# The first normalisation by groups, with a query product among the row transposes and the edges' bounds behind the third query product

## The chip, the cores and the metric

The kernel runs on one core of a Trainium2 chip. Its time is the device time of one execution in microseconds; the median of several executions is taken. TensorE (PE) multiplies and transposes, VectorE (DVE) and ScalarE (ACT) work on vectors, GpSimd (POOL) makes constants and gathers, and SyncE (SP) issues most transfers. Each engine takes its own instructions in order, and semaphores join them.

## What is computed

One layer of a graph network over 1250 nodes of 512 features: the rows are normalised, two branches (an expert graph network and a linear attention) are added to the input, the sum is normalised again and goes through a mixture of 16 experts. The change is in the beginning of the first half:

```python
edge_index = jnp.stack([src, dst])
xn = _layernorm(x, axis=-1)
x = x + _L0_gnn_ref(xn, ...gate_W, gate_b, Wl, bl, Wr..., edge_index) \
      + _L0_mix_ref(xn[None], w_qkv, w_out, b_out)[0]
x = x + _L0_ffn_ref(_layernorm(x, axis=-1)[None], ...)[0]

# in _L0_mix_ref:
qkv = x @ w_qkv
q, k, v = jnp.split(qkv, 3, axis=-1)
q = jax.nn.elu(q) + 1.0
# in _L0_gnn_ref:
gates = jax.nn.softmax(x @ gate_W + gate_b, axis=-1)
aggr = jax.ops.segment_sum(h[src], dst, num_segments=n) * inv_deg
```

The 21250 edges come sorted by `dst`.

## The kernel before

The 1250 rows stand in ten tiles of 128 rows (NT = 10), D = 512 in four blocks (KD = 4). Every engine's program is written out by hand, and its order there is the order of execution.

SP loads X in three groups of three tiles (X_TILES = 3) and a last tile, then the edges (e_raw), then WQKV (line 397), the weights of query, key and value; behind it come the fills of some buffers in memory.

VectorE normalises (`normalise`, line 1035): statistics of all ten tiles (line 1040), their aggregation, the variance plus epsilon (`var_done`), after ScalarE's square root (line 755, `std_done`) a chain of five small operations on ten columns, and the ten rows (line 1055, each adds to `xn_done`). A second function of the same work, `normalise_groups` (line 1001), goes by groups of three tiles: the variance of a group, then that of the next, then the rows of the first. Before the change only the second normalisation, at 828 us, uses it, with `deviation` on ScalarE for the roots.

TensorE transposes each tile in four blocks (line 1608) into the banks B[0] and B[1] in turn; ScalarE copies each to XT (line 759, `xt_done`). Then come the edges. VectorE has made the keys of the edges from their indices (lines 1062 to 1070, `edge_keys`); TensorE transposes them (lines 1615 to 1619, `edge_pe`); VectorE finds from them, for each window of 32 destination nodes, the tiles of edges in which it begins and ends (lines 1075 to 1090, `edge_bounds`); TensorE turns these bounds into one row (`window_bounds`, line 1632), and VectorE makes whole numbers of them (lines 1093 to 1096, `bounds_out`).

The query products are twelve (line 1653, through the helper `product`, line 1598): three chunks of some 428 nodes times four blocks of columns, in B[0] and B[1] in turn. For each ScalarE makes an exponential (lines 770 and 772, `q_exp`) and VectorE the feature (line 1102, `q_done`). On TensorE the order is: first query product, `window_bounds`, second query product, logits of the gate for tile 0, third query product, logits for tile 1, first pair of windows, fourth query product, and so on. A pair of windows (`window_pair`, line 1636) is twelve products of one-hot matrices; VectorE makes these (`hot_pair`, lines 1107 and 1108) and reads their place from the bounds. The first of these pairs stands behind the second query feature on VectorE. Behind the twelve query products come ten key and ten value products with further pairs of windows between them.

Of the kernel before, what the change touches and what calls it, by code (L numbers as in the profile page):

```python
# [26 lines left out]
P = 128  # L27
# [4 lines left out]
KD = D // P  # L32
# [51 lines left out]
def program(nc, x, src, dst, gate_w, gate_b, wl, bl, wr, w_qkv, w_out, b_out, ffn_gate, ffn_bias,  # L84
# [222 lines left out]
    def cols(n):  # L307
        return slice(n * P, (n + 1) * P)
# [442 lines left out]
    @block.scalar  # L751
    def _(act):

        act.wait_ge(S["var_done"], 1)
        act.activation(rstd[:, 1, :], rstd[:, 0, :], ACT.Sqrt).then_inc(S["std_done"], 1)
        act.preload_act_table(ACT.Exp)
        for i in range(NT):
            act.wait_ge(S["xt_pe"], i + 1)
            act.activation(XT[:, :, cols(i)], B[i % 2][:, :].rearrange("p (k n) -> p k n", k=KD),
                           ACT.Copy).then_inc(S["xt_done"], 1)  # L760

        def window_pair(p):
# [149 lines left out]
        for q in range(WB):  # L912
            act.wait_ge(S["prep_pe"], q + 1)
            dest = GUW[0][:, 0, :, cols(q)] if q < GU // P else DNW[0][:, 0, :, cols(q - GU // P)]
            act.activation(dest, bank4(PREP_BANKS[q % PRING]), ACT.Copy).then_inc(S["prep_h"], 1)
        def deviation(c):
            g = slice(c * X_TILES, min((c + 1) * X_TILES, NT))
            act.wait_ge(S["var_done"], c + 2)
            act.activation(rstd[:, 1, g], rstd[:, 0, g], ACT.Sqrt).then_inc(S["std_done"], 1)

        deviation(0)
        deviation(1)

        def logits_out(i):
            act.wait_ge(S["f_lg"], i + 1)
# [1 line left out]

        for i in range(NT):
            if i in (X_TILES, 2 * X_TILES):
                deviation(i // X_TILES + 1)  # L930
# [61 lines left out]
    def _(dve):  # L992
        done = [0]

        def link(ins):

            done[0] += 1
            ins.then_inc(S["chain"], 1)
            dve.wait_ge(S["chain"], done[0])

        def normalise_groups():

            groups = [range(t0, min(t0 + X_TILES, NT)) for t0 in range(0, NT, X_TILES)]

            def variance(c):
                dve.wait_ge(x_in[c], 32)
                g = slice(groups[c][0], groups[c][-1] + 1)
                for i in groups[c]:
                    last = dve.bn_stats(stats[:, i, :], X[:, i, :])
                link(last)  # L1010
                for i in groups[c]:
                    last = dve.bn_aggr(mv[:, i, :], stats[:, i, :])
                link(last)
                link(dve.tensor_scalar(rstd[:, 0, g], mv[:, g, 1], EPS, None, ALU.add))
                dve.sem_inc(S["var_done"], 1)

            def rows(c):
                g = slice(groups[c][0], groups[c][-1] + 1)
                dve.wait_ge(S["std_done"], c + 2)
                link(dve.reciprocal(rstd[:, 2, g], rstd[:, 1, g]))  # L1020
                link(dve.tensor_tensor(rstd[:, 3, g], rstd[:, 2, g], rstd[:, 2, g], ALU.mult))
                link(dve.tensor_tensor(rstd[:, 3, g], rstd[:, 3, g], rstd[:, 0, g], ALU.mult))
                link(dve.tensor_scalar(rstd[:, 3, g], rstd[:, 3, g], -0.5, 1.5, ALU.mult, ALU.add))
                link(dve.tensor_tensor(rstd[:, 3, g], rstd[:, 3, g], rstd[:, 2, g], ALU.mult))
                for i in groups[c]:
                    dve.tensor_scalar(XR[:, i, 0:D], X[:, i, :], mv[:, i, 0:1], rstd[:, 3, i:i + 1],
                                      ALU.subtract, ALU.mult).then_inc(S["xn_done"], 1)
# [7 lines left out]
        def normalise(dest):  # L1035

            for i in range(NT):
                if i % X_TILES == 0:
                    dve.wait_ge(x_in[i // X_TILES], 16)
                last = dve.bn_stats(stats[:, i, :], X[:, i, :])  # L1040
            link(last)
            for i in range(NT):
                last = dve.bn_aggr(mv[:, i, :], stats[:, i, :])
            link(last)
            link(dve.tensor_scalar(rstd[:, 0, :], mv[:, :, 1], EPS, None, ALU.add))
            dve.sem_inc(S["var_done"], 1)
            dve.wait_ge(S["std_done"], 1)
            link(dve.reciprocal(rstd[:, 2, :], rstd[:, 1, :]))

            link(dve.tensor_tensor(rstd[:, 3, :], rstd[:, 2, :], rstd[:, 2, :], ALU.mult))  # L1050
            link(dve.tensor_tensor(rstd[:, 3, :], rstd[:, 3, :], rstd[:, 0, :], ALU.mult))
            link(dve.tensor_scalar(rstd[:, 3, :], rstd[:, 3, :], -0.5, 1.5, ALU.mult, ALU.add))
            link(dve.tensor_tensor(rstd[:, 3, :], rstd[:, 3, :], rstd[:, 2, :], ALU.mult))
            for i in range(NT):
                dve.tensor_scalar(dest[:, i, 0:D], X[:, i, :], mv[:, i, 0:1], rstd[:, 3, i:i + 1],
                                  ALU.subtract, ALU.mult).then_inc(S["xn_done"], 1)

        normalise(XN)


        dve.wait_ge(S["edge_in"], 6 * 16)
# [7 lines left out]
        link(dve.tensor_reduce(e_mm[:, :, 0], e_f[:, :, 0, :], AX.X, ALU.min))  # L1069
        link(dve.tensor_reduce(e_mm[:, :, 1], e_f[:, :, 0, :], AX.X, ALU.max))  # L1070
        dve.sem_inc(S["edge_keys"], 1)
        dve.wait_ge(S["consts"], 1)
        dve.wait_ge(S["edge_pe"], 1)
        T = B[2][:, :].rearrange("p (g k t) -> p g k t", g=2, k=2)
# [25 lines left out]
        def feature(n, dest, e_tile, bank, exp_sem, done_sem):  # L1100
            dve.wait_ge(S[exp_sem], n + 1)
            dve.scalar_tensor_tensor(dest, bank, 0.0, e_tile, op0=ALU.max, op1=ALU.add).then_inc(S[done_sem], 1)

        def one_hots(slot, v, tile_col, window):

# [43 lines left out]
            link(dve.tensor_tensor(coef[:, :, :], M4[:, 0:NT, :], lg[:, :, 0:GE], ALU.mult))  # L1149

        for n in range(12):
            (c, w), j = CHUNKS[n // KD], n % KD
            feature(n, QT[:, j, c:c + w], expo[n % 2][:, 0:w], B[n % 2][:, 0:w], "q_exp", "q_done")
            if n == 1:
                hot_pair(0)
            if n in PAIR_AFTER_Q:
                hot_pair(PAIR_AFTER_Q[n] + 1)
# [263 lines left out]
            low_part(pair[1], pair[0], bank4(PREP_BANKS[q % PRING]), "prep_l")  # L1421
        dve.wait_ge(S["fgt_pe"], 1)
        dve.tensor_copy(fgT[:, :, :], B[2][:, 0:KD * NE].rearrange("p (k e) -> p k e", e=NE)).then_inc(S["fgt_done"], 1)
        normalise_groups()
        STEPS = 8

        def gates(n, c, shared=None):
# [159 lines left out]
    def _(pe):  # L1587
# [11 lines left out]
            return last  # L1599


        pe.wait_ge(S["consts"], 1)
        for i in range(NT):
            pe.wait_ge(S["xn_done"], i + 1)
            if i >= 2:
                pe.wait_ge(S["xt_done"], i - 1)
            for k in range(KD):
                last = pe.transpose(B[i % 2][:, cols(k)], XN[:, i, cols(k)], ident[:, :])
            last.then_inc(S["xt_pe"], 1)

        pe.wait_ge(S["edge_keys"], 1)
        pe.wait_ge(S["consts"], 1)
        T = B[2][:, :].rearrange("p (g k t) -> p g k t", g=2, k=2)
        for g, n in ((0, P), (1, ET - P)):
            pe.transpose(T[:, g, 0, 0:n], e_f[0:n, g, 3, :], ident[0:n, 0:n])
            pe.transpose(T[:, g, 1, 0:n], e_f[0:n, g, 1, :], ident[0:n, 0:n])
            for k in range(2):
                c = k * ET + g * P
                last = pe.matmul(B[3][0:NW, c:c + n], e_mm[0:n, g, k:k + 1].to_broadcast([n, NW]), ident[0:n, 0:n],
                                 start=True, stop=True)  # L1620
        last.then_inc(S["edge_pe"], 1)
# [7 lines left out]
        def window_bounds():  # L1629
            pe.wait_ge(S["edge_bounds"], 1)  # L1630
            for k in range(3):
                last = pe.matmul(B[4][0:1, k * NW:(k + 1) * NW], lohi[:, 2 + k:3 + k], ident[0:NW, 0:NW],
                                 start=True, stop=True)
            last.then_inc(S["edge_pe"], 1)
# [10 lines left out]
                last.then_inc(S["win_pe"], 1)  # L1645


        pe.wait_ge(S["wqkv_in"], 16)
        for n in range(12):
            (c, w), j = CHUNKS[n // KD], n % KD  # L1650
            if n >= 2:
                pe.wait_ge(S["q_done"], n - 1)
            product(B[n % 2][:, 0:w], [(WQKV[:, k, cols(j)], XT[:, k, c:c + w]) for k in range(KD)])\
                .then_inc(S["q_pe"], 1)
            if n == 0:
                window_bounds()
                pe.wait_ge(S["small_in"], 16 * 3)
            elif n <= NT:
                gate_logits(n - 1)
            if n in PAIR_AFTER_Q:  # L1660
                window_pair(PAIR_AFTER_Q[n])
# [400 lines left out]
```

## Time and profile before

| | |
|---|---|
| median of three runs | 1339.21 us (1338.01 to 1341.57) |
| the profiled execution | 1335.34 us |
| its span, first to last instruction | 1333.6 us |
| PE busy | 1242.8 us, 93% |
| DVE busy | 704.8 us, 53% |
| ACT busy | 438.9 us, 33% |
| mean granted clock of TensorE | 0.984 |

A row of the timeline gives start and duration in us, engine, line, operation, what is written from what, the number of instructions, and in brackets how long the engine idled before it and what it waited for. Rows that stand together merge instructions of one kind. A matmul in 32 bits is recorded as two instructions, so that a product over four blocks has eight. The end of a matmul is modelled. A table of stages gives for each stretch the busy time of each engine and the clock granted to TensorE as a share of full speed.

### The profile page before, as it was taken

To read this page: it belongs to the slowest core of one execution; us is meant where nothing else is said; L and a number is where in the kernel's file an instruction comes from. 1 tells how busy PE (TensorE), PEld (TensorE's weight loads), DVE (VectorE), ACT (ScalarE), POOL (GpSimd) and SP (SyncE) were. 2 spreads that over 40 slices of the span, in tenths; PEclk is the share of its full clock that TensorE was granted. 3 is DMA by queue.
4 is the path that set the end of the run, shared out by engine and by line. 5 is a ranking of instruction groups with operands and counts; after the bars stand their busy time and mean duration, and the time that the engine had idled before them with its cause. 6 is when DMAs were issued, how large, how long until landed. Compare 5 with 4: busy or idle time off the path is not lost.

```text
span 1333.6 us, 20393 instructions
## 1 busy us (share of the span) xinstructions
PE 1242.8 (93%) x6004; PEld 965.5 (72%) x6005; DVE 704.8 (53%) x1918; ACT 438.9 (33%) x785; POOL 233.2 (17%) x286
## 2 busy tenths in 40 slices
PE   4999988999999999999999986899899999999994
PEld 3654455777878888887888875687688888888783
DVE  6788865565562453346333525584554455447552
ACT  3333214244351243225222313322332243235331
POOL 2000010015013003300331032116411111110111
PEclk9999998999999999999999999899999999999998
DMA  9600000344344334433443244018753355337522
GB/s 351 237 1 1 1 32 1 110 163 129 111 151 102 124 120 112 93 119 131 99 107 118 86 148 130 0 25 265 209 162 56 58 141 142 56 59 229 138 48 32
DMA packets 72211, 146.62 MB, mean 110 GB/s; under 512 B 11826, under 2 KB 12560, under 8 KB 72148
## 3 DMA queue, kind: packets, MB, share of 16 engines
q1 hardware_dynamic: 54468, 99.41, 22.0%
q0 software_dynamic: 17680, 46.43, 16.4%
q8 instruction: 32, 0.52, 0.2%
q14 instruction: 31, 0.25, 0.1%
HBM read 87.15 MB, written 58.67 MB: 109 GB/s over the span
## 4 chain that ended last, share of the span: by engine, by line
PE 58%; DMA 7%; DVE 4%; issue 4%; POOL 3%; ACT 1%; DVEq 0%; SPq 0%; POOLq 0%; ACTq 0%
PE B L1977 19%; PE B L1829 16%; PE B L1836 8%; PE B L1760 7%; PE B L1913 3%; DMA arow<-counts,idxA 2%; DMA xg<-slots 2%; PE B L1860 2%; DMA out_rows<-y,y_tok 2%; POOL chosen_ids L604 1%; PE B L1958 1%; POOL slots L720 1%; PE B L2019 1%; PE B L1853 1%; PE B L1900 1%
## 5 line engine op out<-in xcount | busy, mean ns | idle before, releaser
L1977 PE MATMUL B<-GUWH,xtH 128*128 (+1 forms) x344 | 144.5, 420 | 0.8 <-DVE xtL L1416 0.8
L1977 PE MATMUL B<-GUWL,xtH 128*128 (+1 forms) x344 | 136.0, 395 | 0.0
L1977 PE MATMUL B<-GUWH,xtL 128*128 (+1 forms) x344 | 135.9, 395 | 0.0
L711 POOL DMA_INDIRECT out_rows<-y,y_tok x44 | 69.1, 1570 | 370.8 <-ACT y L957 360.8
L1108 DVE TENSOR_SCALAR key<-iota_key,keyT,neg_win 128x320 bf16<-128x320 int16 x240 | 89.2, 372 | 0.0
L1760 PE MATMUL B<-GH,conv 128*128 128x512 f32 x210 | 82.2, 392 | 2.9 <-ACT conv L840 2.9
L1760 PE MATMUL B<-GL,conv 128*128 128x512 f32 x210 | 81.9, 390 | 0.0
L834 ACT ACTIVATE hsXH<-XT 128x512 fp32r<-128x512 f32 x40 | 25.3, 631 | 163.6 <-PE B L1829 161.5
L1977 PE MATMUL B<-DNWH,htH 128*128 x176 | 75.3, 428 | 1.7 <-DVE htL L1416 1.7
L1977 PEld LDWEIGHTS B<-GUWH,xtL 128*128 128x128 f32 x344 | 64.6, 188 | 15.7
L1977 PEld LDWEIGHTS B<-GUWH,xtH 128*128 128x128 f32 x344 | 64.8, 188 | 12.6 <-DVE xtL L1416 0.9
L957 ACT ACTIVATE y<-B,y_gate 128x512 f32<-128x512 f32 x44 | 30.3, 688 | 132.3 <-PE B L1977 83.0
L1977 PEld LDWEIGHTS B<-GUWL,xtH 128*128 128x128 f32 x344 | 65.0, 189 | 11.1
L1375 DVE TENSOR_TENSOR tr<-B,b 128x512 f32<-128x512 f32 x40 | 27.7, 692 | 84.2 <-PE B L1829 82.7
L1107 DVE TENSOR_SCALAR low<-iota_low,lowT 128x128 bf16<-128x128 int16 x240 | 65.8, 274 | 11.7 <-PE B L1644 10.0
L1598 PE MATMUL B<-WQKV,XT 128*128 128x512 f32 x160 | 70.8, 592 | 0.0
L1977 PE MATMUL B<-DNWL,htH 128*128 x176 | 69.6, 395 | 0.0
L1977 PE MATMUL B<-DNWH,htL 128*128 x176 | 69.5, 395 | 0.0
L1913 PE MATMUL B<-ident,raw 128*128 128x128 f32 x432 | 64.5, 274 | 4.2 <-DVE GUWL L1416 2.7
L1913 PEld LDWEIGHTS B<-ident,raw 128*128 128x128 f32 x432 | 52.6, 141 | 20.5 <-DVE DNWL L1416 3.6
L1829 PE MATMUL B<-W1H,hsXH 128*128 128x512 f32 x160 | 63.2, 395 | 1.3 <-DVE hsAL L1260 1.3
L1829 PE MATMUL B<-W1L,hsXH 128*128 128x512 f32 x160 | 62.9, 393 | 0.0
(371 smaller groups left out, 2789.0 us busy)
## 6 DMA issues: line engine op xcount, KB each, us to landing
raw<-in_L_ffn_expert_gate_up SPq DMA_DIRECT2D x16, 1024.0 KB, 5.3
slots<-fill SPq DMA_DIRECT2D x5, 2112.0 KB, 19.6
hidden<-tr SPq DMA_DIRECT2D x40, 256.0 KB, 2.0
xg<-slots SPq DMA_DIRECT2D x34, 264.0 KB, 2.7
raw<-in_L_ffn_expert_down SPq DMA_DIRECT2D x8, 1024.0 KB, 5.7
counts<-astage SPq DMA_DIRECT2D x10, 648.0 KB, 3.1
W1R<-in_L_gnn_Wr SPq DMA_DIRECT2D x4, 1024.0 KB, 6.0
W1R<-in_L_gnn_Wl SPq DMA_DIRECT2D x4, 1024.0 KB, 8.4
```

The lines of the kernel that those rows point to most:

```text
L711: pool.indirect_dma_start(out=out, out_offset=bass.IndirectOffsetOnAxis(ap=y_tok[:, 0:1], axis=0), in_=y[:, :], in_offset=None, compute_op ...
L957: act.activation(y[:, :], B[5][:, :], ACT.Copy, scale=y_gate[:, 0:1]).then_inc(S["y_done"], 1)
L1107: dve.tensor_scalar(low1[:, slot, v, :], iota_low[:, :], lowT[:, tile_col], None, ALU.is_equal)
L1108: return dve.tensor_scalar(key1[:, slot, v, :], iota_key[:, :], keyT[:, tile_col], neg_win[:, window], ALU.subtract, ALU.is_equal)
L1375: dve.tensor_tensor(tr[i % 2][:, :], B[2 - i % 2][:, :], b1[:, :], ALU.add).then_inc(S["t_done"], 1)
L1598: last = pe.matmul(bank, a, b, start=start and n == 0, stop=stop and n == len(todo) - 1)
L1760: last = pe.matmul(bank, counts[:, a, :], part[:, a, :], start=not begun and a == 0 and m == 0, stop=stop and a == NT - 1 and m == 1, skip ...
L1829: last = pe.matmul(B[2 - i % 2][:, :], rows[2 * (k // KD) + a][:, k % KD, :], W1[b][:, k, :], start=k == 0 and n == 0, stop=k == K2 - 1 an ...
L1836: last = pe.matmul(B[0][:, :], rows[a][:, k, :], W2[b][:, k0 + k, :], start=not begun and k == 0 and n == 0, stop=begun and k == KD - 1 an ...
L1860: last = pe.transpose(bank[:, cols(a - a0)], arow[:, cols(a)], ident[:, :])
L1913: last = pe.transpose(B[PREP_BANKS[q % PRING]][:, cols(k)], raw[:, q, cols(k)], ident[:, :])
L1977: last = pe.matmul(bank, rows[a][:, k, :], weights[b](k), start=k == 0 and n == 0, stop=k == KD - 1 and n == 2)
```

## The change

The first normalisation goes by groups too: `normalise_groups` takes its destination and its layer, `normalise` is gone, and `deviation` on ScalarE stands at the beginning with the roots of groups 0 and 1 ahead of the copies, group 2 ahead of the copy of tile 3, group 3 and the load of the exponential table ahead of the copy of tile 6. The row transposes use B[6] and B[7]. Behind the transposes of tile 5 TensorE waits for WQKV and makes the first query product. The edges' transposes move behind the copies of all tiles, `window_bounds` from behind the first to behind the third query product. VectorE makes the first query feature between the edges' keys and the bounds. Nothing changes on the queues of SP and POOL.

```diff
@block.scalar
-        act.wait_ge(S["var_done"], 1)
-        act.activation(rstd[:, 1, :], rstd[:, 0, :], ACT.Sqrt).then_inc(S["std_done"], 1)
-        act.preload_act_table(ACT.Exp)
+        def deviation(c, layer):
+            g = slice(c * X_TILES, min((c + 1) * X_TILES, NT))
+            act.wait_ge(S["var_done"], len(x_in) * layer + c + 1)
+            act.activation(rstd[:, 1, g], rstd[:, 0, g], ACT.Sqrt).then_inc(S["std_done"], 1)
+
+        deviation(0, 0)
+        deviation(1, 0)
         for i in range(NT):
+            if i in (X_TILES, 2 * X_TILES):
+                deviation(i // X_TILES + 1, 0)
+            if i == 2 * X_TILES:
+                act.preload_act_table(ACT.Exp)
             act.wait_ge(S["xt_pe"], i + 1)
-            act.activation(XT[:, :, cols(i)], B[i % 2][:, :].rearrange("p (k n) -> p k n", k=KD),
+            act.activation(XT[:, :, cols(i)], B[6 + i % 2][:, :].rearrange("p (k n) -> p k n", k=KD),
...
@block.vector
-        def normalise_groups():
+        def normalise_groups(dest, layer):
...
-                dve.wait_ge(x_in[c], 32)
+                dve.wait_ge(x_in[c], 16 * layer + 16)
...
-                dve.wait_ge(S["std_done"], c + 2)
+                dve.wait_ge(S["std_done"], len(groups) * layer + c + 1)
...
-        normalise(XN)
+        normalise_groups(XN, 0)
...
         dve.sem_inc(S["edge_keys"], 1)
+        def feature(n, dest, e_tile, bank, exp_sem, done_sem):
...
+        query_feature(0)
         dve.wait_ge(S["consts"], 1)
         dve.wait_ge(S["edge_pe"], 1)
...
         for n in range(12):
-            (c, w), j = CHUNKS[n // KD], n % KD
-            feature(n, QT[:, j, c:c + w], expo[n % 2][:, 0:w], B[n % 2][:, 0:w], "q_exp", "q_done")
+            if n >= 1:
+                query_feature(n)
             if n == 1:
                 hot_pair(0)
...
-        normalise_groups()
+        normalise_groups(XR, 1)
...
@block.tensor
+        def query(n):
+            (c, w), j = CHUNKS[n // KD], n % KD
+            product(B[n % 2][:, 0:w], [(WQKV[:, k, cols(j)], XT[:, k, c:c + w]) for k in range(KD)])\
+                .then_inc(S["q_pe"], 1)
+
         pe.wait_ge(S["consts"], 1)
         for i in range(NT):
...
             last.then_inc(S["xt_pe"], 1)
-
-        pe.wait_ge(S["edge_keys"], 1)
...
+            if i == 5:
+                pe.wait_ge(S["xt_done"], 4)
+                pe.wait_ge(S["wqkv_in"], 16)
+                query(0)
 
         pe.wait_ge(S["xt_done"], NT)
+
+        def edge_rows():
+            pe.wait_ge(S["edge_keys"], 1)
...
-        pe.wait_ge(S["wqkv_in"], 16)
         for n in range(12):
-            (c, w), j = CHUNKS[n // KD], n % KD
             if n >= 2:
                 pe.wait_ge(S["q_done"], n - 1)
...
+            if n >= 1:
+                query(n)
             if n == 0:
-                window_bounds()
+                edge_rows()
                 pe.wait_ge(S["small_in"], 16 * 3)
             elif n <= NT:
+                if n == 2:
+                    window_bounds()
                 gate_logits(n - 1)
             if n in PAIR_AFTER_Q:
                 window_pair(PAIR_AFTER_Q[n])
```

## Rows read from the trace of the kernel before

**Rows 1.** Stages: us, busy (instructions) of PE, PEld, DVE, ACT, POOL; PEclk, DMA, GB/s

```profile
28.95:40.16 11.21, 10.39 (x46) 5.95 (x45) 7.57 (x31) 2.61 (x5) 0.59 (x4) 1.00 1.06 385
40.16:200.00 159.84, 153.89 (x630) 84.63 (x630) 127.53 (x508) 46.02 (x88) 4.59 (x3) 1.00 0.11 40
```

**Rows 2.** Timeline (start us, us, engine, line): from the bounds to the fourth product

```profile
28.65 0.37 PE L1632 MATMUL B<-ident,lohi 40*1 40x40 f32 x6 [0.98 <-DVEq L1091]
...
28.95 3.14 PE L1598 MATMUL B<-XT,WQKV 128*128 128x428 f32 x8
...
30.16 0.60 DVE L1102 SCALAR_TENSOR_TENSOR QT<-B,expo 128x428 f32<-128x428 f32 x1 [0.15 <-DVE bounds_i L1096]
...
33.28 0.60 DVE L1102 SCALAR_TENSOR_TENSOR QT<-B,expo 128x428 f32<-128x428 f32 x1 [2.51 <-ACT expo L772]
...
34.64 0.25 DVE L1107 TENSOR_SCALAR low<-iota_low,lowT 128x128 bf16<-128x128 int16 x1 [0.76 <-issue]
...
35.69 0.95 PE L1598 MATMUL B<-gw,XT 128*128 128x4 f32 x8
...
40.16 3.04 PE L1598 MATMUL B<-XT,WQKV 128*128 128x428 f32 x8
```

**Rows 3.** Timeline: the first normalisation on DVE, the table load on ACT

```profile
5.66 1.88 DVE L1040 BATCH_NORM_STATS2 stats<-X 128x6 f32<-128x512 f32 x3 [5.54 <-DMA X<-in_x]
...
13.81 1.28 ACT L756 ACT_TABLE_LOAD   x1
...
14.90 4.66 DVE L1055 TENSOR_SCALAR XN<-X,mv,rstd 128x512 f32<-128x512 f32 x10
```

**Rows 4.** Timeline: the second normalisation by groups on DVE, from its third group

```profile
839.04 1.86 DVE L1009 BATCH_NORM_STATS2 stats<-X 128x6 f32<-128x512 f32 x3
...
842.61 1.46 DVE L1026 TENSOR_SCALAR XR<-X,mv,rstd 128x512 f32<-128x512 f32 x3
...
843.98 0.69 DVE L1009 BATCH_NORM_STATS2 stats<-X 128x6 f32<-128x512 f32 x1
...
848.40 0.16 DVE L1020 RECIPROCAL rstd<-rstd 128x1 f32<-128x1 f32 x1 [0.71 <-ACT rstd L919]
...
849.37 0.55 DVE L1026 TENSOR_SCALAR XR<-X,mv,rstd 128x512 f32<-128x512 f32 x1
```

**Rows 5.** Timeline: four of the first row transposes and their copies

```profile
20.72 1.17 PE L1608 MATMUL B<-ident,XN 128*128 128x128 f32 x8 [0.24 <-ACT XT L759]
...
22.80 1.14 ACT L759 ACTIVATE XT<-B 128x512 f32<-128x512 f32 x2 [0.27 <-PE B L1608]
```

**Rows 6.** The instructions on tile WQKV: its transfer

```profile
L397 SPq DMA_DIRECT2D WQKV<-in_L_mix_w_qkv x1: 480/480/480, 6.2 to 6.2; - x1
...
DMA to landing us min/median/max: 14.6/14.6/14.6
```

**Rows 7.** Timeline: the edges' keys on DVE, their transposes, the first query product

```profile
19.46 0.29 DVE L1062 TENSOR_SCALAR e_int<-e_raw 128x256 int32<-128x256 int32 x1
...
22.02 0.42 DVE L1070 TENSOR_REDUCE e_mm<-e_f 128x2 f32<-128x256 f32 x1
...
23.14 0.27 PE L1615 MATMUL B<-ident,e_f 128*128 128x128 f32 x1
...
24.52 3.14 PE L1598 MATMUL B<-XT,WQKV 128*128 128x428 f32 x8
...
24.71 0.29 DVE L1075 COPY keyT<-B 128x128 f32<-128x128 f32 x1 [2.27 <-PE B L1619]
```

**Rows 8.** Line 1608's transposes, before and after 18.6 us: duration ns min/median/max

```profile
L1608 PE MATMUL B<-ident,XN x14: 313/421/447, 15.6 to 18.5; 128*128 128x128 f32 x14
...
L1608 PE MATMUL B<-ident,XN x28: 272/273/418, 18.3 to 23.0; 128*128 128x128 f32 x28
```

**Rows 9.** Stages, columns as in rows 1: later, behind an idle time of TensorE

```profile
206.50:213.00 6.50, 6.10 (x9) 3.10 (x10) 3.18 (x6) 1.58 (x4) 0.00 (x0) 0.50 0.00 1
```

**Rows 10.** Timeline: the first products in that stretch

```profile
206.90 1.80 PE L1598 MATMUL B<-QT,KVB 128*128 128x428 f32 x2 [2.42 <-DVE expo L1235]
```

More of the change, by code:

```diff
@@ L915, in _ @@
             act.activation(dest, bank4(PREP_BANKS[q % PRING]), ACT.Copy).then_inc(S["prep_h"], 1)
[L916 to L922, printed above, removed]
+        deviation(0, 1)
+        deviation(1, 1)
         def logits_out(i):
@@ L929, in _ @@
             if i in (X_TILES, 2 * X_TILES):
-                deviation(i // X_TILES + 1)
+                deviation(i // X_TILES + 1, 1)
             if i == 2 * X_TILES:
@@ L1025, in rows @@
                 for i in groups[c]:
-                    dve.tensor_scalar(XR[:, i, 0:D], X[:, i, :], mv[:, i, 0:1], rstd[:, 3, i:i + 1],
+                    dve.tensor_scalar(dest[:, i, 0:D], X[:, i, :], mv[:, i, 0:1], rstd[:, 3, i:i + 1],
                                       ALU.subtract, ALU.mult).then_inc(S["xn_done"], 1)
@@ L1033, in normalise_groups @@
             rows(len(groups) - 1)
[L1035 to L1056, printed above, removed]
-        normalise(XN)
+        normalise_groups(XN, 0)
         dve.wait_ge(S["edge_in"], 6 * 16)
@@ L1071, in _, with query_feature @@
         dve.sem_inc(S["edge_keys"], 1)
+        def feature(n, dest, e_tile, bank, exp_sem, done_sem):
+            dve.wait_ge(S[exp_sem], n + 1)
+            dve.scalar_tensor_tensor(dest, bank, 0.0, e_tile, op0=ALU.max, op1=ALU.add).then_inc(S[done_sem], 1)
+        def query_feature(n):
+            (c, w), j = CHUNKS[n // KD], n % KD
+            feature(n, QT[:, j, c:c + w], expo[n % 2][:, 0:w], B[n % 2][:, 0:w], "q_exp", "q_done")
+        query_feature(0)
         dve.wait_ge(S["consts"], 1)
@@ L1097, in _ @@
         dve.sem_inc(S["bounds_out"], 1)
-        def feature(n, dest, e_tile, bank, exp_sem, done_sem):
-            dve.wait_ge(S[exp_sem], n + 1)
-            dve.scalar_tensor_tensor(dest, bank, 0.0, e_tile, op0=ALU.max, op1=ALU.add).then_inc(S[done_sem], 1)
         def one_hots(slot, v, tile_col, window):
@@ L1599, in product @@
             return last
+        def query(n):
+            (c, w), j = CHUNKS[n // KD], n % KD
+            product(B[n % 2][:, 0:w], [(WQKV[:, k, cols(j)], XT[:, k, c:c + w]) for k in range(KD)])\
+                .then_inc(S["q_pe"], 1)
         pe.wait_ge(S["consts"], 1)
@@ L1607, in _ @@
             for k in range(KD):
-                last = pe.transpose(B[i % 2][:, cols(k)], XN[:, i, cols(k)], ident[:, :])
+                last = pe.transpose(B[6 + i % 2][:, cols(k)], XN[:, i, cols(k)], ident[:, :])
             last.then_inc(S["xt_pe"], 1)
-        pe.wait_ge(S["edge_keys"], 1)
[L1612 to L1621, printed above, removed]
-        pe.wait_ge(S["xt_done"], NT)
+            if i == 5:
+                pe.wait_ge(S["xt_done"], 4)
+                pe.wait_ge(S["wqkv_in"], 16)
+                query(0)
+        pe.wait_ge(S["xt_done"], NT)
+        def edge_rows():
+            pe.wait_ge(S["edge_keys"], 1)
+            pe.wait_ge(S["consts"], 1)
+            T = B[2][:, :].rearrange("p (g k t) -> p g k t", g=2, k=2)
+            for g, n in ((0, P), (1, ET - P)):
+                pe.transpose(T[:, g, 0, 0:n], e_f[0:n, g, 3, :], ident[0:n, 0:n])
+                pe.transpose(T[:, g, 1, 0:n], e_f[0:n, g, 1, :], ident[0:n, 0:n])
+                for k in range(2):
+                    c = k * ET + g * P
+                    last = pe.matmul(B[3][0:NW, c:c + n], e_mm[0:n, g, k:k + 1].to_broadcast([n, NW]), ident[0:n, 0:n],
+                                     start=True, stop=True)
+            last.then_inc(S["edge_pe"], 1)
         def gate_logits(i):
@@ L1645, in window_pair @@
                 last.then_inc(S["win_pe"], 1)
-        pe.wait_ge(S["wqkv_in"], 16)
         for n in range(12):
-            (c, w), j = CHUNKS[n // KD], n % KD
             if n >= 2:
                 pe.wait_ge(S["q_done"], n - 1)
-            product(B[n % 2][:, 0:w], [(WQKV[:, k, cols(j)], XT[:, k, c:c + w]) for k in range(KD)])\
-                .then_inc(S["q_pe"], 1)
+            if n >= 1:
+                query(n)
             if n == 0:
-                window_bounds()
+                edge_rows()
                 pe.wait_ge(S["small_in"], 16 * 3)
             elif n <= NT:
+                if n == 2:
+                    window_bounds()
                 gate_logits(n - 1)
```

## The prediction

> **What bounds the kernel now.** I read the stage tables first, then the timeline of the first 41 us engine by engine, then the list of waits of TensorE, and last the second normalisation, which already runs by groups and so gives the prices. The change touches only the work ahead of the fourth query product (40.16 us). Behind that point TensorE is the bound: it is busy for 153.9 of the 159.8 us up to 200, VectorE for 127.5 [rows 1]. Ahead of it the order of one chain counts, and the reader should see three things there. First, TensorE idles until the first normalised rows come at 15.6 us. Second, the edges' bounds run between the query products: the bounds' transposes (L1632) at 28.65, then the second query product at 28.95, the logits behind the third product at 35.69 [rows 2]. Third, the fourth product starts only at 40.16, since the first window pair ahead of it needs twelve one-hot pairs from VectorE, which begin at 34.64 [rows 2]. These one-hots need the bounds, so what holds the fourth product is the time at which the bounds are ready, and not the time of the first query product.
>
> **Where all engines meet again.** At the start of the fourth query product the old and the new order have done the same work: three query products, two sets of logits, one window pair. VectorE takes the third query feature and the second hot pair next, in both. So the change is worth the difference of this one point, carried through a stage in which TensorE is full. I work out where it comes.
>
> **Part 1, normalisation by groups.** Removed: ten row statistics in one go, one square root, one chain of five small operations, and the ten rows, which ended at 19.56 (14.90 + 4.66) [rows 3]. Added: three more chains and three more roots. Prices are those of the second normalisation: from the statistics of a group to those of the next, 4.94 us (839.04 to 843.98); from them to the first row of the group before, 3.57 (to 842.61) [rows 4]. Statistics of group 0 begin at 5.66 as now [rows 3]; the small chain takes 0.97 (848.40 to 849.37) [rows 4], so a group's variance takes 3.57 - 0.97 = 2.6. Group 1 begins at 8.2, the chain of group 0 follows its variance, and the first row starts at 8.2 + 3.6 = 11.8 instead of 14.90. Group 2 begins at 8.2 + 4.9 = 13.2, rows of group 1 start at 16.7 and end near 18.2. From group 2's statistics to the end of the last row are 849.37 + 0.55 - 839.04 = 10.9, of which 0.71 is a wait for ScalarE that is not forced here [rows 4]: the last row ends at 23.3 to 24.1, about 4 us later than now. So the first tiles come 3 us earlier and the last 4 us later. Two of the roots and the load of the exponential table stand on ScalarE ahead of the copies of tiles 3 and 6. I put them at nothing: rows 3 to 5 come later than the roots, and the copy of tile 6 waits for the early product. Without that cover the table load would cost its 1.28 us [rows 3].
>
> **Part 2, the first query product among the transposes.** It stands behind tile 5 on TensorE's queue, and tiles 6 to 9 are queued behind it. Now ten tiles take 9.0 us from the first row's start to the end of the last copy (14.90 to 22.80 + 1.14) [rows 3, 5], so three of them from 16.7 take some 2.7 (an estimate): tile 5 is through at about 19.4. But the product also waits for WQKV, whose transfer is issued at 6.2 and lands 14.6 us later, at 20.8 [rows 6]; nothing of the transfers is moved, so Q = 20.9. It takes 3.14 us [rows 7]. Then four tiles of transposes and copies, 3.22 us from the first transpose of such four to the end of the last copy (20.72 to 22.80 + 1.14) [rows 5]: 27.3.
>
> **Part 3, the edges.** On VectorE the eight key operations (19.46 to 22.44, 2.98 us) [rows 7] now follow the last row: ready at 26.3 to 27.1, just hidden behind TensorE's 27.3. With 0.2 for the semaphore the edge transposes take 27.5 to 28.8 (1.38, from 23.14 to 24.52) [rows 7]. So the second query product starts at 28.8 against 28.95: **0.1 us won** for all of the early product. The moved first feature is hidden: VectorE idles for TensorE there. If WQKV lands a microsecond later, this point moves by as much. If the keys bound it instead of the copies, it would be at best 26.3 + 1.4 = 27.7, 1.2 us won.
>
> **Part 4, the bounds behind the third query product.** From the second product to the end of the third are 6.74 us (28.95 to 35.69) [rows 2]. VectorE's part from the edge transposes to the bounds takes 3.94 (24.71 to 28.65) [rows 2, 7], so it is ready 2.6 us early and waits; every VectorE step behind it waits too, the second query feature and the first hot pair among them. The bounds' transposes to the next feature are 1.51 (28.65 to 30.16), that feature to the first one-hot 1.36 (33.28 to 34.64), and the hot pair to the fourth product 5.52 (34.64 to 40.16) [rows 2]. Sum: 28.8 + 6.74 + 1.51 + 1.36 + 5.52 = 43.9, against 40.16: **3.8 us lost at full clock**. Put otherwise: TensorE had 3.1 us of product to run while VectorE made the bounds, and now it has run that product before, with WQKV just landed, and idles longer later. The copies that POOL makes after the bounds are first waited for behind the twelfth query feature (gate_maximum, line 1120), and cost nothing.
>
> **The clock.** Early transposes took a median of 421 ns, those after 18.6 us 273 ns [rows 8]: TensorE comes out of its idle time at half clock and rises while it transposes. Elsewhere, after an idle time of 2.42 us, two products took 1.80 us [rows 10] and the stretch was granted 0.50, the lower of the two levels (1.2 of 2.4 GHz) [rows 9]. The change has two such places. The early product follows a first burst of three tiles, a pause until about 17 and three more tiles; wholly at half clock it would cost 3.1 us more (3.14 doubled). And TensorE now idles or runs thin products from about 36.9 (35.5 and the bounds' transposes and logits behind) to 43.9, seven us, where it had 3.5; if its clock falls there, the fourth product starts at half clock and pays up to another 3.1. So the clock costs between 0 and 6.2 us. I take 1.2: the early product's nearest row is the present burst, in which the clock was up by 18.6 us, so it should pay little; the long stall resembles the 2.42 us, but twelve thin products lie in it. That the clock never falls can't be excluded: 0 is the lower end.
>
> The Trainium skill (TensorE: Matmul & The Clock Gate, Part 4: PE-mode transpose) says that the full clock does not engage for transposes, as they do not count as busy in the same way. The trace differs here: nothing but transposes ran before 273 ns was reached [rows 8]. By the page's rule the early product would run at half clock all through, and the sum would be 3.8 + 3.1 = 6.9; the measurement decides, so this is a rival with a small chance.
>
> **Sum.** 3.8 + 1.2 = 5.0 us more. The profiled execution took 1335.34, so it becomes 1340.3; it lies 3.9 below the median of the three runs shown, 1339.21, and the forecast for the median is 1339.21 + 5.0 = 1344.2. What a measurement of this kernel can tell from no change is about 0.3%, 4.0 us, so the forecast lies a little beyond it.
>
> **Rivals.**
> Full clock throughout: 3.8 us, with the landing and the keys 2.7 to 4.0, about 1343.0, within 0.3%. For it: the present thin stretch ahead of 40.16 kept 1.00 [rows 1]. Against it: the stall nearly doubles.
> Half clock at both places, or through all of the early product: 6.2 to 9, about 1346.4. For it: the fall behind an idle time of 2.42 us [rows 9, 10]. Against it: the rise during transposes alone.
> Not slower: the later start is absorbed where TensorE idles behind it. From 40.16 to 200 us it idles for 5.9 us [rows 1]; if that idle time ended at times set elsewhere (a transfer, POOL), the 3.8 to 5.0 us would vanish in it and the kernel would end at 1338 to 1340. It decides from the point at which these waits do not hang on TensorE's own earlier products. What speaks against it: the order there is one of TensorE and the engines that empty its banks, and POOL and the transfers wait for counts of its products (lines 578 and 409), so they shift along.
>
> **How the numbers follow.** Forecast (4.0 to 6.2 us) 0.50; full clock 0.25; both clocks 0.17; absorbed 0.08. The absorbed case and the upper part of the third stay outside, as does the lowest of the second: the range is 2.4 to 8.2 more, 1341.6 to 1347.4. Slower by over 0.3%: the forecast nearly whole, and the clocks' case, 0.65. Within 0.3%: the full clock, the edge of the forecast and most of the absorbed case, 0.30. Faster: 0.05, for an absorption together with the best case of part 3.
>
> **What would show it.** Right: first rows at 11.8 on VectorE; the first query product at 20.9, on TensorE alone waiting for the transfer; the second at 28.8; L1632's successor at 35.6; the first one-hot at 38.4; the fourth product at 43.9 or later, and everything behind it shifted by the same. Query matmuls of the first or fourth product at twice their spacing show the clock's term. Wrong: WQKV there well before tile 5 is done, the bounds ready before 36 us, or a shift that shrinks between 44 and 200 us.

## The result, and the profile after

The median went from 1338.60 to 1342.01 us (19 runs each on the same chips); the ratio is 1.0029, with a 95% interval of 1.0019 to 1.0039. That is 3.9 us more (2.5 to 5.2), inside the stated range, a little under the forecast of 5.0 and at the edge of what can be told from no change (4.0). A second measurement of the same pair (below) gave 1.0032 (1.0017 to 1.0047). Two executions far outside all others, one of 1597.85 us with the normalisation in one go and one of 5010.99 us, the profiled one, with the pair behind the fourth product from before, are in none of the ratios.

The page of the changed kernel, its span and the busy times:

```profile
span 1339.7 us, 20417 instructions
...
PE 1249.7 (93%) x6004; PEld 969.6 (72%) x6005; DVE 707.8 (53%) x1936; ACT 439.1 (33%) x788; POOL 233.4 (17%) x286
```

TensorE is busy 6.9 us longer than before (1249.7 against 1242.8) with the same 6004 instructions; the durations below show some of them at the lower clock. The timeline of TensorE, changed kernel, from the row transposes to the logits behind the fourth query product (line 1598 transposes rows, 1583 makes products, 1627 the bounds, 1639 the window pairs); they answer to [rows 2, 5, 7]:

```profile
12.54 2.95 PE L1598 MATMUL B<-ident,XN 128*128 128x128 f32 x12 [12.54 <-DVE XN L1029]
17.40 2.98 PE L1598 MATMUL B<-ident,XN 128*128 128x128 f32 x12 [1.91 <-DVE XN L1029]
20.90 5.39 PE L1583 MATMUL B<-XT,WQKV 128*128 128x428 f32 x8 [0.52 <-DMA WQKV<-in_L_mix_w_qkv]
...
30.75 3.14 PE L1583 MATMUL B<-XT,WQKV 128*128 128x428 f32 x8
...
37.59 0.37 PE L1627 MATMUL B<-ident,lohi 40*1 40x40 f32 x6
37.89 1.05 PE L1583 MATMUL B<-gw,XT 128*128 128x4 f32 x8
41.06 5.24 PE L1639 MATMUL B<-key,low 128*128 128x320 bf16 x12 [2.12 <-DVE key L1093]
46.09 4.67 PE L1583 MATMUL B<-XT,WQKV 128*128 128x428 f32 x8
50.61 0.95 PE L1583 MATMUL B<-gw,XT 128*128 128x4 f32 x8
```

The reader sees the early product wait for its transfer until 20.90, where it was put, and take 5.39 us where [rows 7] have 3.14. The second product starts at 30.75 instead of 28.95, the bounds stand behind the third product at 37.59, and the fourth product starts at 46.09 instead of 40.16 and takes 4.67 us instead of 3.04 [rows 2]. VectorE, same kernel (lines 1012 and 1029 are statistics and rows, 1050 the last of the edges' keys, 1082 reads the bounds, 1054 is a feature, 1092 a one-hot); these answer to [rows 2 to 4, 7]:

```profile
5.55 1.88 DVE L1012 BATCH_NORM_STATS2 stats<-X 128x6 f32<-128x512 f32 x3 [5.43 <-DMA X<-in_x]
...
11.85 1.46 DVE L1029 TENSOR_SCALAR XN<-X,mv,rstd 128x512 f32<-128x512 f32 x3
...
22.76 0.55 DVE L1029 TENSOR_SCALAR XN<-X,mv,rstd 128x512 f32<-128x512 f32 x1
...
25.76 0.42 DVE L1050 TENSOR_REDUCE e_mm<-e_f 128x2 f32<-128x256 f32 x1
...
38.00 0.27 DVE L1082 COPY row_f<-B 1x120 f32<-1x120 f32 x1 [3.23 <-PE B L1627]
...
39.09 0.60 DVE L1054 SCALAR_TENSOR_TENSOR QT<-B,expo 128x428 f32<-128x428 f32 x1
40.48 0.26 DVE L1092 TENSOR_SCALAR low<-iota_low,lowT 128x128 bf16<-128x128 int16 x1 [0.78 <-issue]
```

First row at 11.85 (11.8 was predicted), last row at 23.3 (23.3 to 24.1), keys at 26.2 (26.3 to 27.1). At 38.00 VectorE has waited 3.23 us for the bounds behind the third product. The stage table shows the clock there, behind the stall (columns as in rows 1):

```profile
42.50:49.20 6.70, 6.57 (x14) 2.57 (x14) 6.70 (x30) 0.87 (x2) 0.00 (x0) 0.50 1.06 387
```

It was granted 0.50 from 42.5 to 49.2, the lower of the two levels (1.2 of 2.4 GHz): the first window pair from there on and most of the fourth product ran at half clock.

A point that all kernels reach in the same state, except where the order of the pairs is changed, is the start of the logits behind the fourth query product. I call it the end of the head. In the first profile of before, with the product that follows:

```profile
43.04 0.95 PE L1598 MATMUL B<-gw,XT 128*128 128x4 f32 x8
43.85 3.11 PE L1598 MATMUL B<-XT,WQKV 128*128 128x426 f32 x8
```

So it was 43.04 before and 50.61 after: 7.6 us later. The spans differ by 6.1 (1339.7 against 1333.6), the medians by 3.4. So the head lost more than the kernel.

### The profile page after: what moved, and what is told of

Same layout as the page of the kernel before. It is cut to its first block, busy times and chain, and to the rows that moved or that the text cites. A ratio compares the mean times of both kernels' runs of the same rounds, so it can differ in the third digit from the quotient of the medians.

```text
span 1339.7 us, 20417 instructions
## 1 busy us (share of the span) xinstructions
PE 1249.7 (93%) x6004; PEld 969.6 (72%) x6005; DVE 707.8 (53%) x1936; ACT 439.1 (33%) x788; POOL 233.4 (17%) x286
## 4 chain that ended last, share of the span: by engine, by line
PE 57%; DMA 7%; DVE 4%; issue 3%; POOL 2%; ACT 1%; DVEq 0%; SPq 0%; POOLq 0%; ACTq 0%
PE B L1972 19%; PE B L1824 15%; PE B L1831 8%; PE B L1755 6%; PE B L1908 3%; DMA arow<-counts,idxA 2%; DMA xg<-slots 2%; PE B L1855 2%; DMA out_rows<-y,y_tok 1%; PE B L1953 1%; POOL slots L720 1%; PE B L2014 1%; PE B L1848 1%; PE B L1583 1%; PE B L1895 1%
## 5 line engine op out<-in xcount | busy, mean ns | idle before, releaser
L1092 DVE TENSOR_SCALAR low<-iota_low,lowT 128x128 bf16<-128x128 int16 x240 | 65.1, 271 | 11.8 <-PE B L1639 10.0
L1824 PE MATMUL B<-W1H,hsXL 128*128 128x512 f32 x160 | 62.3, 389 | 0.0
```

Of the source, the lines that this page charges most:

```text
L1092: dve.tensor_scalar(low1[:, slot, v, :], iota_low[:, :], lowT[:, tile_col], None, ALU.is_equal)
L1824: last = pe.matmul(B[2 - i % 2][:, :], rows[2 * (k // KD) + a][:, k % KD, :], W1[b][:, k, :], start=k == 0 and n == 0, stop=k == K2 - 1 an ...
```

## The experiments

Times are against the kernel before, from the ratio of runs on the same chip. The fourth query product, at 40.16 before, is the mark by which the orders are compared.

### Only the normalisation by groups

```diff
-        normalise(XN)
+        normalise_groups(XN, 0)
```

with the roots by groups on ScalarE; all else as before.

> The kernel before, with the first normalisation by groups and nothing else. My theory: the last row comes some 4 us later, the edges' keys at 26.2 instead of 22.4, and since TensorE transposes the edges ahead of the first query product here, that product starts at 27.7 to 27.9 instead of 24.52 and all behind it shifts: 3.2 us slower than before (0.24%), the fourth query product at 43.4. So alone the groups cost almost as much as the whole change, but in the change this cost lies under the wait for WQKV and the early product. Rival (the groups are a gain, as the first rows come 3 us earlier): within 0.5 us of before or faster.

Measured: 1.0016 (0.9999 to 1.0033), 2.1 us slower (0.1 faster to 4.4 slower); median 1342.41 against 1339.02. Of its timeline on TensorE, and its clock:

```profile
28.46 5.11 PE L1578 MATMUL B<-XT,WQKV 128*128 128x428 f32 x8
...
45.61 3.04 PE L1578 MATMUL B<-XT,WQKV 128*128 128x428 f32 x8
```

```profile
18.90:32.30 13.40, 10.67 (x37) 6.66 (x36) 9.67 (x36) 4.40 (x8) 0.00 (x0) 0.50 1.05 386
```

The first product came at 28.46 instead of 24.52, as the edges' transposes waited for the keys; some of that delay is the clock, which by the trace's clock records had risen at 15.4 and fallen again at 18.8; it was granted 0.50 for the next 13.4 us. The fourth came at 45.61, where 43.4 was expected. So alone the groups are no gain, and the rival falls in the profile; the time itself leaves no change possible.

### Only the bounds behind the third product

```diff
+        query_feature(0)
         dve.wait_ge(S["edge_pe"], 1)
...
             if n == 0:
-                window_bounds()
                 pe.wait_ge(S["small_in"], 16 * 3)
             elif n <= NT:
+                if n == 2:
+                    window_bounds()
                 gate_logits(n - 1)
```

> The kernel before, with only the bounds' transposes moved behind the third query product (and the first query feature ahead of the bounds on VectorE, without which this order would stand still). My theory: the first query product stays at 24.5, the second starts at 27.5, the bounds' transposes come at 34.2, the first one-hot at 37.1 instead of 34.64, the fourth query product at 42.6 instead of 40.16: 2.5 us slower than before (0.18%). Rival (the order of the bounds costs nothing, the change loses by the grouped normalisation): within 0.5 us of before, or 1 us faster, as the second product starts 1.4 us earlier.

Measured: 1.0024 (1.0008 to 1.0039), 3.2 us slower (1.1 to 5.2). TensorE:

```profile
25.03 6.01 PE L1603 MATMUL B<-XT,WQKV 128*128 128x428 f32 x16
...
34.74 0.37 PE L1637 MATMUL B<-ident,lohi 40*1 40x40 f32 x6
...
43.35 3.63 PE L1603 MATMUL B<-XT,WQKV 128*128 128x428 f32 x8
```

The first product started at 25.03, since the clock rose later in this execution; from there to the fourth product are 18.3 us, 15.6 in [rows 2, 7], so the order costs 2.7 (2.5 was expected). By the middle values this part alone is most of the measured loss (3.2 of 3.9 us).

### The change, with the normalisation in one go

```diff
-        normalise_groups(XN, 0)
+        normalise(XN)
```

> The kernel after, with the first normalisation in one go again (its early query product and the bounds behind the third product kept). My theory: the early product still waits for WQKV at 20.9, tiles 6 to 9 and the edges' transposes follow as in the change, the second product starts at 28.8 with the clock up (the transposes ahead of it run without a pause), the fourth at 43.9: 3.8 us slower than before (0.28%), so no different from the change apart from the clock (the changed kernel's profile has 2.2 us of it on the early product). Rival (the grouped normalisation is what costs): within 1 us of before.

Measured: 1.0037 (1.0020 to 1.0054), 5.0 us slower (2.7 to 7.2). TensorE:

```profile
20.82 3.11 PE L1603 MATMUL B<-XT,WQKV 128*128 128x428 f32 x8
...
28.39 3.14 PE L1603 MATMUL B<-XT,WQKV 128*128 128x428 f32 x8
...
43.96 4.47 PE L1603 MATMUL B<-XT,WQKV 128*128 128x428 f32 x8
```

Without the groups the change loses as much. The early product starts at the same time, which the transfer sets, and took 3.11: here the transposes ahead of it run without a pause and the clock was up. The second product at 28.39 is what the order gives at full clock (28.8 was predicted). The fourth at 43.96 (43.9 predicted) already stood in a stretch granted 0.50, from 40.0 on; at full clock it came at 43.64 in a run below.

### The change, with the bounds behind the second product

```diff
             elif n <= NT:
-                if n == 2:
-                    window_bounds()
                 gate_logits(n - 1)
+                if n == 1:
+                    window_bounds()
```

> The kernel after, with the bounds' transposes behind the second query product and its logits instead of behind the third. My theory: they run about 4.1 us behind the start of the second product instead of 6.7, so the first one-hot and the fourth query product come 2.6 us earlier: 1.2 us slower than before at full clock (0.1%), 2.6 us faster than the change. Rival (the early product and its wait for WQKV cost, or the clock alone): no different from the change, 3.9 us slower than before.

Measured: 1.0010 (0.9999 to 1.0021), 1.3 us slower (0.1 faster to 2.8 slower), 2.6 less than the change. TensorE:

```profile
30.70 3.14 PE L1583 MATMUL B<-XT,WQKV 128*128 128x428 f32 x8
...
34.82 0.37 PE L1627 MATMUL B<-ident,lohi 40*1 40x40 f32 x6 [0.20 <-DVEq L1080]
...
43.35 4.35 PE L1583 MATMUL B<-XT,WQKV 128*128 128x428 f32 x8
```

The second product starts where it does in the changed kernel (30.70 against 30.75, the early product at half clock again), the bounds come 4.1 us behind it instead of 6.8, the fourth product 2.7 earlier (43.35 against 46.09). The place of the bounds is thus worth what the sum says.

### The change, with TensorE kept at work in its pauses, twice

```diff
+            if i == 3:
+                idle_work(6)
             pe.wait_ge(S["xn_done"], i + 1)
...
+            if n == 2:
+                idle_work(16)
             if n in PAIR_AFTER_Q:
                 window_pair(PAIR_AFTER_Q[n])
```

> The kernel after, with transposes of the identity into a bank that nobody reads any more at that time, in two pauses of TensorE: six between tiles 2 and 3, sixteen ahead of the first window pair. It adds no result. In the profile of the changed kernel the early product took 5.39 us instead of 3.14 and the fourth 4.67 instead of 3.04, 3.9 us in sum at half clock. My theory: the clock stays up or rises earlier, the early product takes 3.1 to 4.3, the fourth 3.1; the order alone still costs 3.8 us against before, so 0.28% slower than before, and the median gains at most 1.5 us against the change. Rival (the clock is what the change costs): 3 to 4 us faster than the change, so within 1 us of before.

Measured: 1.0010 (0.9995 to 1.0024), 1.3 us slower. Then again, beside the change itself:

> The kernel after with TensorE kept at work in its two pauses (the kernel of the fifth experiment) once more, beside the change itself. If the clock has its share as measured so far, it is 1 to 3 us faster than the change and 1.3 to 3 us slower than before (the order's share; the fourth product at 43.6 again). If the clock costs nothing on the median, it is no different from the change; if the clock is all, no different from before.

> The kernel after, unchanged, beside the next one on the same chip. My theory: 3 to 5 us slower than before; in the profile the clock falls in the stall ahead of the first window pair again, and the fourth product takes 4 us or more.

Measured: 1.0030 (1.0012 to 1.0048) with the pauses filled, 1.0032 (1.0017 to 1.0047) for the change. Early and fourth product in the first profile, then in the second, then in the change's second:

```profile
20.82 3.11 PE L1583 MATMUL B<-XT,WQKV 128*128 128x428 f32 x8 [0.67 <-ACT XT L767]
...
43.64 3.04 PE L1583 MATMUL B<-XT,WQKV 128*128 128x428 f32 x8
```

```profile
20.81 5.36 PE L1583 MATMUL B<-XT,WQKV 128*128 128x428 f32 x8 [0.43 <-DMA WQKV<-in_L_mix_w_qkv]
...
45.88 4.70 PE L1583 MATMUL B<-XT,WQKV 128*128 128x428 f32 x8
```

```profile
21.09 4.75 PE L1583 MATMUL B<-XT,WQKV 128*128 128x428 f32 x8 [0.70 <-ACT XT L767]
...
45.65 4.36 PE L1583 MATMUL B<-XT,WQKV 128*128 128x428 f32 x8
...
49.84 0.95 PE L1583 MATMUL B<-gw,XT 128*128 128x4 f32 x8
```

In the first profile the clock stayed up (granted 1.00 from 20.7 to 187), and the whole order costs 3.5 us at the fourth product (43.64 against 40.16). In the second the added work did not help: both products ran at half clock for most of their time. So the edit does not do reliably what it was made for, and the two times (1.3 and 4.0 us, the second beside 4.3 for the change) don't tell whether the clock costs the median anything. The order's part at full clock is told by the first profile; the clock's share of the median stays open.

### The first window pair behind the fourth product, from the change and from before

```diff
-            if n in PAIR_AFTER_Q:
+            if n == 3:
+                window_pair(0)
+            elif n in PAIR_AFTER_Q and n > 2:
                 window_pair(PAIR_AFTER_Q[n])
```

on TensorE alone.

> The kernel after, with the same move: the first window pair behind the fourth query product and its logits. My theory (the change loses by TensorE's stall ahead of the first window pair and by nothing else): at full clock the fourth product starts at 37.7, the pair is through at 44.2, the fifth starts at 44.5 against 43.85 of before: 0.6 us slower than before, 3.2 us faster than the change; half clock on the early product adds up to 2.2. Rival (the loss is the early product's wait and the later rows): no different from the change, 3.9 us slower than before.

Measured: 1.0005 (0.9987 to 1.0024), 0.7 us slower (1.7 faster to 3.2 slower). TensorE:

```profile
17.40 2.98 PE L1598 MATMUL B<-ident,XN 128*128 128x128 f32 x12 [1.91 <-DVE XN L1029]
21.04 3.11 PE L1583 MATMUL B<-XT,WQKV 128*128 128x428 f32 x8 [0.66 <-ACT XT L767]
...
37.62 4.83 PE L1583 MATMUL B<-XT,WQKV 128*128 128x428 f32 x8 [0.81 <-DVE QT L1054]
...
43.10 1.79 PE L1639 MATMUL B<-key,low 128*128 128x320 bf16 x12
44.73 3.02 PE L1583 MATMUL B<-XT,WQKV 128*128 128x426 f32 x8
```

The fourth product fills the stall, the pair behind it waits for nothing (1.79), and the fifth starts at 44.73 (44.5 was expected; 43.85 before), though the fourth ran mostly at half clock. The early product took 3.11 here, at full clock, though the burst ahead of it has the same pause of 1.91 us as in the change. From the kernel before:

> The kernel before, with the first window pair behind the fourth query product and its logits on TensorE, so that this product fills the stall; no other queue changes. My theory: the fourth product starts at 36.4, the window pair is through at 40.6, the fifth product starts at 40.9 instead of 43.85, and VectorE, which is not shifted, catches up: 2.9 us faster than before (0.22%). Rival (VectorE binds behind this point): within 0.7 us of before, as its features and hot pairs come no earlier.

Measured: 0.9977 (0.9963 to 0.9992), 3.1 us faster (1.1 to 5.0); 2.9 was expected. No timeline stands beside it, so where it gains is argued from its time alone. The same edit thus gains about as much from before (3.1) as from the change (3.9 - 0.7 = 3.2), and with it in both kernels the change still has the longer median, 1338.76 against 1336.22 us. So the two runs show what filling the stall is worth; they do not show that nothing but the stall makes the change slower. In the filled order the fourth product waits for the second feature (0.81, QT), which stands behind the bounds on VectorE.

### The first hot pair ahead of the second feature, twice

```diff
         for n in range(12):
+            if n == 1:
+                hot_pair(0)
             (c, w), j = CHUNKS[n // KD], n % KD
             feature(n, QT[:, j, c:c + w], ...)
-            if n == 1:
-                hot_pair(0)
```

in the kernel before.

> The kernel before, with the first hot pair ahead of the second query feature on VectorE, which waits 2.5 us for its exponential there. My theory (the fourth product waits for the first hot pair alone): first one-hot at 31.5 instead of 34.64, the second feature behind it at 36.8, fourth query product at 37.4 instead of 40.16: 2.7 us faster than before (0.2%). Rival (what stands ahead of 40 us does not reach the end of the kernel): no different from before.

Measured: 0.9958 (0.9941 to 0.9975), 5.6 us faster (3.3 to 7.9), twice what was expected.

> The kernel before with the first hot pair ahead of the second query feature once more, since its first measurement (5.6 us faster, 3.3 to 7.9) was over twice the 2.7 us that the order gives. In its profile the stall ahead of the fourth product is gone and the clock does not fall there; in the second profile of the kernel before it did, and the logits behind the fourth product began at 44.48 instead of 43.04, against 41.63 with the hot pair first. So by the head of the kernel I expect 1.4 to 2.9 us less than before, 0.1 to 0.2%. If the first size comes again, 0.4%, something behind the head gains too, which my theory has no place for.

Measured: 0.9962 (0.9947 to 0.9977), 5.1 us faster (3.1 to 7.1). VectorE, then TensorE, in the first profile:

```profile
30.80 0.60 DVE L1102 SCALAR_TENSOR_TENSOR QT<-B,expo 128x428 f32<-128x428 f32 x1 [0.15 <-DVE bounds_i L1096]
32.19 0.26 DVE L1107 TENSOR_SCALAR low<-iota_low,lowT 128x128 bf16<-128x128 int16 x1 [0.78 <-issue]
```

```profile
37.13 1.79 PE L1644 MATMUL B<-key,low 128*128 128x320 bf16 x12
38.76 3.04 PE L1598 MATMUL B<-XT,WQKV 128*128 128x428 f32 x8
41.63 0.95 PE L1598 MATMUL B<-gw,XT 128*128 128x4 f32 x8
```

VectorE goes from the first feature straight to the one-hots instead of waiting 2.51 us for the second exponential [rows 2]; the window pair finds its inputs ready (1.79), and the stall is gone. This has the largest gain of all versions, though its interval overlaps that of the pair moved behind the fourth product. Its head ends at 41.63 and 41.34 in the two profiles, on the mean 2.3 us ahead of the two profiles of before (43.04 and, below, 44.48); the measured gain is larger by some 3 us, and where these come from is not settled. Behind the head the two profiles took 1292.3 and 1291.7 us (span less the head's end), more than the 1290.6 of the one profile of before and less than the 1297.5 of the other, so the profiles do not place them.

### The kernel before, again

> The kernel before, unchanged, as one more profile and as a measure of what no change looks like: ratio 1.000 within 0.15%. In the profile shown, its clock was up at 18.6 us and the fourth query product started at 40.16; in the profiles of kernels that begin alike (the one with the first hot pair ahead, the one with the bounds alone moved) the rise came at 20.6 to 20.8 and the first product 0.5 to 0.6 us later. I expect the fourth product at 40.2 to 40.8 here: with it the order's share of the change is 3.0 to 3.8 us and not more.

Measured: 0.9999 (0.9983 to 1.0015); its profiled execution took 1343.74 us, 8.4 more than the first. TensorE and the clock:

```profile
38.26 2.63 PE L1644 MATMUL B<-key,low 128*128 128x320 bf16 x6 [0.24 <-DVE key L1108]
40.68 3.96 PE L1598 MATMUL B<-XT,WQKV 128*128 128x428 f32 x8
44.48 0.95 PE L1598 MATMUL B<-gw,XT 128*128 128x4 f32 x8
```

```profile
39.20:42.40 3.20, 3.20 (x7) 1.45 (x8) 3.20 (x15) 0.44 (x1) 0.00 (x0) 0.50 1.05 385
```

The clock fell in the stall of the kernel before too: its fourth product took 3.96, and the head ended at 44.48 instead of 43.04. The execution on which the prediction was built was a quick one, 3.3 us under the median of its 19 (1338.60); this one is 6.9 over its own (1336.81).

## Why the prediction was right

**The order: right, part by part.** Rows by groups, the landing of WQKV, the keys hidden behind the copies: each came within 0.3 us. The second product at full clock was to start at 28.8 and did so at 28.39; the fourth at 43.9, measured 43.96 (normalisation in one go) and 43.64 (pauses filled). The term of 3.8 us measured 3.5 to 3.8 against the first profile of before, and 3.0 to 3.3 against the second, whose fourth product starts at 40.68. That most of the loss sits in the bounds' place is shown by taking single parts: bounds alone 2.7 us at the fourth product, the bounds one product earlier 2.7 back. Filling the stall adds no proof, since it gains as much from before. The groups are not its cause: taken out of the change they give nothing back (5.0 against 3.9 us, the intervals overlap), though alone they delay the first product.

**The clock: right in mechanism, mis-sized.** I took 1.2 us. In the two profiles of the change it was 2.2 + 1.6 (5.39 - 3.14 and 4.67 - 3.04) and 1.6 + 1.3. The step that failed is "the early product's nearest row is the present burst, in which the clock was up by 18.6 us, so it should pay little": the product paid 2.2 and 1.6 us. The present burst runs without a pause, the new one has 1.91 us of idle time in its middle and waits again ahead of the product, and with the burst whole (normalisation in one go) the product took 3.11. But the pause alone does not decide. With it the product took 5.39 and 4.75 in the change, 5.44 with the bounds behind the second product, and 3.11 with the pair behind the fourth; with the pause filled it took 3.11 and 5.36. Why it differs from one execution to the next stays open. Also "the present thin stretch ahead of 40.16 kept 1.00" held for one execution; in the second profile of before it did not, and 1.4 us of the head went to it. Net of that the change pays some 2.7 us more for its clock than the kernel before (3.9 and 2.9, on the mean 3.4, less half of 1.4).

The Trainium skill's sentence that the full clock does not engage for transposes (TensorE: Matmul & The Clock Gate, Part 4: PE-mode transpose) is not what this case shows: behind transposes alone the early product ran at 3.11 in three profiles, though mostly at half clock in four others.

**Carried through: probably too much, and not settled.** The heads of the two profiles of the change end at 50.2 on the mean (50.61 and 49.84), those of before at 43.8 (43.04 and 44.48): 6.5 us. Of this 3.9 to 4.3 are left in the medians. I had said that the shift goes through unchanged, since TensorE is full. Up to 200 us, where the prediction said to look, nothing had shrunk: the first product of the features with the sums of keys and values (QT, KVB) started at 199.9 and 203.0 before, at 209.1 and 208.3 in the change. If these heads are typical of the medians, some 2 us came back behind that, and the profiles show one place. From the first products with the edge counts to the first layer's weights (before, before again, change, change again; columns as in rows 1):

```profile
254.60:325.10 70.50, 64.30 (x348) 54.76 (x346) 42.34 (x105) 32.47 (x50) 23.27 (x27) 0.98 0.52 175
```

```profile
257.80:330.70 72.90, 65.90 (x348) 56.10 (x346) 42.39 (x105) 32.46 (x50) 23.26 (x27) 0.95 0.50 169
```

```profile
262.50:331.30 68.80, 64.21 (x348) 54.62 (x346) 41.95 (x105) 32.48 (x50) 23.61 (x27) 0.98 0.52 179
```

```profile
261.80:331.20 69.40, 64.22 (x348) 54.67 (x346) 41.78 (x105) 32.45 (x50) 23.61 (x27) 0.98 0.51 177
```

The stage took 70.5 and 72.9 us before and 68.8 and 69.4 after. TensorE's clock falls in it in all four, but not at the same work. Two profiles a side are few, and other stages differ by as much from one execution to the next of the same kernel; why it falls elsewhere behind a shifted head is open. Against it: all that stands behind the head's end took 1290.6 and 1297.5 us before, 1289.1 and 1287.8 in the change, and between 1289.5 and 1293.9 in nine profiles of the other kernels, so that the second profile of before stands out more than the change does. The absorption that I had as a rival is thus possible in part, by another cause than the one I gave, and not shown.

So the forecast came near by an order that was sized right and, as far as these profiles tell, by luck: two errors of about 2 us cancel, a clock too cheap and a shift carried too faithfully. The rival "full clock throughout" has the number nearest to the measurement, 3.8, but not its mechanism: the clock fell in both profiles of the change.

## What to carry to other kernels

When work is moved forward out of a queue, ask what it covered: here the first query product had covered the time in which VectorE makes the edges' bounds, and done early it left TensorE idle later. Look at the chain that ends last in the stage (bounds, one-hots, window pair), and order every engine for it: one step of VectorE put ahead of a step that waits anyway gained 5 us, where three rearrangements lost 4. And read a second profile of the kernel before: a gain of a few us is smaller than what one execution differs from the next.

## What the runs showed of the hardware that I had not expected

A rise of the clock need not last. With the groups alone it rose at 15.4 us, just behind the transposes of the first three tiles (12.30 to 15.26), and fell at 18.8, though TensorE was back at work at 17.2; it was then granted 0.50 for 13.4 us in which TensorE's records cover 10.67. In the changed kernel the early product still ran mostly at half clock, as its 5.39 us show. Ahead of or in the fourth product the clock fell in each profile that had the long stall unfilled (the change twice, bounds alone, one go), and in neither profile with the first hot pair ahead. But it fell as well with the bounds behind the second product (4.35), with the stall filled by the fourth product itself (4.83), and in one of the two profiles of before; with the groups alone it did not (3.04). So the stall's length does not tell it alone. With sixteen transposes put into the stall it stayed up in one execution; in the other it was at half clock in the fourth product:

```profile
46.00:49.20 3.20, 3.20 (x6) 1.57 (x5) 3.20 (x16) 0.44 (x1) 0.00 (x0) 0.50 1.06 388
```
